# The first channel mix without a stage of its own: woven into the attention rounds, two blocks ahead of the queries

## The chip, the cores and the metric

The kernel runs on all 8 cores of one Trainium2 chip. Each core computes one sequence of the batch (4096 tokens of 1024 numbers) and exchanges nothing with the others. The metric is the device time in microseconds (us) of the slowest core.

## What is computed

One sequence goes through four layers, each with a residual and a layernorm ahead of it (cut to what matters here; softmax, heads and the state-space scan are left out):

```python
def channel_mix(x):                          # x: 4096 x 1024, W_*: 1024 x 1024
    x_prev = shift_down_by_one_token(x)      # zeros ahead of the first token
    xr = mu_r * x + (1 - mu_r) * x_prev
    xk = mu_k * x + (1 - mu_k) * x_prev
    r = sigmoid(xr @ W_r.T)
    k = square(relu(xk @ W_k.T))
    return r * (k @ W_v.T)

x1 = x  + state_space_layer(layernorm(x))
x2 = x1 + channel_mix(layernorm(x1))         # the first mix
x3 = x2 + causal_attention(layernorm(x2))    # 16 heads of 64
y  = x3 + channel_mix(layernorm(x3))         # the second mix, same weights
```

## The kernel before

The 4096 tokens are cut into 8 blocks of 512. The program has stages with a barrier after each: stage 0 and stage A (the state-space layer, x to x1), stage B (the first mix, x1 to x2), and the attention stage (x2 to y). Between the stages x1, x2 and x3 lie in DRAM.

**Stage B** (`pe_b`, `act_b`, `dve_b`, `sp_b`) runs the first mix for the 8 blocks in turn. The three weight matrices are loaded into SBUF once. For one block TensorE (PE) transposes the normalized input (L1251) and runs 64 matmuls of 512 columns for K (L1272), 64 for R (L1287) and 64 for W, the product with W_v (L1302). It ends by writing x2.

**The attention stage** (`pe_f`, `act_f`, `dve_f`, `sp_f`, `pool_f`) has for query block `qm` 8 pairs of heads with 4 qm + 4 key tiles each; one key tile is a step, two steps are a round. So the blocks 0 to 7 have 16, 32, 48, 64, 80, 96, 112 and 128 rounds. In a round PE issues the scores of two steps (L1865), ACT their exponentials (L1989), and PE the products with V (L1891) and the sums (L1897) of the round before. After that the round takes a share of the *side list*: everything else that the stage computes, in one fixed order `SIDE`, made by `side_list` and dealt out to the rounds by `share`, so that each round of a block gets about as many matmuls. The items of a block of tokens `mg` are

- S3, Z3, N3: load the rows of x2, statistics, 1/sigma on ACT, normalize on DVE; T3: transpose on PE, copy on ACT
- QK (8 matmuls), PM (1 matmul): queries and keys with the rotary embedding; V (8 matmuls); keys and values go to DRAM (`kh`, `vh`) and come back pair by pair into `kb` and `vb` (`act_f_load`)
- P: the projection of the attention's output, x2 to x3
- S2, Z2, N2, T2: the same front for the mix, from x3; MX: the two mixed inputs xk and xr (3 DVE instructions for each of 8 chunks); K, R, W: 8 items of 8 matmuls each

All engines and both DMA issuers (SP for loads, POOL for stores) walk the side list in this one order. An item waits in line: when a T3 is not ready, PE stands still, and the attention rounds behind it too. Single buffers (`xn2`, `xk`, `xr`, `kact`, `th`) let one mix follow the other. K waits until all of MX is done. Weights stream from DRAM for each use: 256 KB for a QK or K item (4 slots), 1 MB for four V, P, R or W items (2 slots). The side list's matmuls alternate between two PSUM banks, freed by DVE or ACT.

Where the items stand before: ahead of the first round (the lead-in) BR (the bias row of the projection) and the queries and keys of block 0. In attention block b: the queries and keys of block b + 1, the projection of block b - 1, and second mixes by the table `MIXES_AT`: one each in blocks 2 to 6, two in block 7, and one after the last round. The function `front` puts its 12 items one by one between earlier PE items, so that a front is spread over the items ahead of its T3 or T2.

Of the kernel before, what the change touches and what calls it, by code (L numbers as in the profile page):

```python
# [1197 lines left out]
def signals_b(c):
    for n in ("bwr", "bwk", "bwv"):
        c.s[n] = c.nc.alloc_semaphore(n)  # L1200
    for b in range(8):
        for n in ("bx", "bs"):
            c.s["%s%d" % (n, b)] = c.nc.alloc_semaphore("%s%d" % (n, b))
    c.b = signals(c.nc, "b", "mv ln rs xn tp xev halo dx mix kmm rel ka rmm sig vmm og o")


def sp_b_load(c, e, tag, mg):
    src = c.x1 if tag == 1 else c.x3
    for tt in range(4):
        n = 4 * mg + tt  # L1210
        b = n % 8
        use = 4 * (tag - 1) + n // 8
        if n >= 8:
            e.wait_ge(c.s["bs%d" % b], 16 * use)
        e.dma_start(c.xt[:, b * DM:(b + 1) * DM],
                    src[n * 128:(n + 1) * 128, :]).then_inc(c.s["bx%d" % b], 16)


def sp_b(c, e, tag):
    s = c.s  # L1220
    dst = c.x2 if tag == 1 else c.y_out
    sp_b_load(c, e, tag, 0)
    for mo in range(NCH):
        e.dma_start(c.wk_sb[:, mo * 1024:(mo + 1) * 1024], c.wkb_h[mo]).then_inc(s["bwk"], 16)
    for half in range(2):
        e.dma_start(c.wr_sb[:, half * 4096:(half + 1) * 4096], c.wrb_h[half]).then_inc(s["bwr"], 16)
    for half in range(2):
        e.dma_start(c.wv_sb[:, half * 4096:(half + 1) * 4096], c.wfb_h[half]).then_inc(s["bwv"], 16)
    sp_b_load(c, e, tag, 1)
    for mg in range(NMEGA):  # L1230
        i = (tag - 1) * NMEGA + mg
        for tt in range(4):
            n = 4 * mg + tt
            b = n % 8
            e.wait_ge(c.b.o.sem, 8 * i + 2 * tt + 2)
            e.dma_start(dst[n * 128:(n + 1) * 128, :],
                        c.xt[:, b * DM:(b + 1) * DM]).then_inc(s["bs%d" % b], 16)
        if mg + 2 < NMEGA:
            sp_b_load(c, e, tag, mg + 2)
    for b in range(8):  # L1240
        e.wait_ge(s["bs%d" % b], 16 * 4 * tag)


def pe_b_tp(c, e, tag, mg, tt):

    i = (tag - 1) * NMEGA + mg
    e.wait_ge(c.b.xn.sem, 4 * i + tt + 1)
    if 4 * i + tt >= 2:
        e.wait_ge(c.b.xev.sem, 4 * i + tt - 1)
    for cc in range(NCH):  # L1250
        ins = e.transpose(c.pb["T1" if tt % 2 == 0 else "T2"][:, cc * 128:(cc + 1) * 128],  # L1251
                          c.xnt[:, tt * DM + cc * 128:tt * DM + (cc + 1) * 128], c.idb)
    c.b.tp.up(ins)


def pe_b(c, e, tag):
    s, pb = c.s, c.pb
    for tt in range(4):
        pe_b_tp(c, e, tag, 0, tt)
    for mg in range(NMEGA):  # L1260
        i = (tag - 1) * NMEGA + mg
        bb = (mg % 2) * NCH * 512
        more = mg + 1 < NMEGA
        if mg == 0:
            e.wait_ge(s["bwk"], 128)
        for mo in range(NCH):
            if 8 * i + mo >= 2:
                e.wait_ge(c.b.rel.sem, 8 * i + mo - 1)
            for kc in range(NCH):
                if mo == 0:  # L1270
                    e.wait_ge(c.b.mix.sem, 16 * i + 2 * kc + 1)
                ins = e.matmul(pb["AB"[mo % 2]][:, 0:512],  # L1272
                               c.wk_sb[:, mo * 1024 + kc * 128:mo * 1024 + (kc + 1) * 128],
                               c.xk[:, bb + kc * 512:bb + (kc + 1) * 512],
                               start=(kc == 0), stop=(kc == 7))
            c.b.kmm.up(ins)
            if more and mo >= 6:
                pe_b_tp(c, e, tag, mg + 1, mo - 6)
        if mg == 0:
            e.wait_ge(s["bwr"], 32)  # L1280
        e.wait_ge(c.b.mix.sem, 16 * i + 16)
        for g in range(8):
            tt, half = g // 2, g % 2
            if 8 * i + g >= 2:
                e.wait_ge(c.b.sig.sem, 8 * i + g - 1)
            for kc in range(NCH):
                ins = e.matmul(pb["CD"[g % 2]][:, 0:512],  # L1287
                               c.xr[:, bb + kc * 512 + tt * 128:bb + kc * 512 + (tt + 1) * 128],
                               c.wr_sb[:, half * 4096 + kc * 512:half * 4096 + (kc + 1) * 512],
                               start=(kc == 0), stop=(kc == 7))  # L1290
            c.b.rmm.up(ins)
            if more and g < 2:
                pe_b_tp(c, e, tag, mg + 1, g + 2)
        if mg == 0:
            e.wait_ge(s["bwv"], 32)
        e.wait_ge(c.b.ka.sem, 8 * i + 8)
        for g in range(8):
            tt, half = g // 2, g % 2
            if 8 * i + g >= 2:
                e.wait_ge(c.b.og.sem, 8 * i + g - 1)  # L1300
            for kc in range(NCH):
                ins = e.matmul(pb["EF"[g % 2]][:, 0:512],  # L1302
                               c.kact[:, kc * 512 + tt * 128:kc * 512 + (tt + 1) * 128],
                               c.wv_sb[:, half * 4096 + kc * 512:half * 4096 + (kc + 1) * 512],
                               start=(kc == 0), stop=(kc == 7))
            c.b.vmm.up(ins)
# [141 lines left out]

# [809 lines left out]
```

## Time and profile before

| what | us |
|---|---|
| median of the timed runs (2 runs: 4562.77 and 4612.72) | 4587.74 |
| the profiled execution | 4353.96 |
| its span on the core shown (core 7), first to last instruction | 4352.4 |
| shortest span of the 8 cores | 4329.4 |

The two timed runs lie about 5% above the profiled execution; all stretches below are of the profiled one. Its mean granted TensorE clock is 0.925 to 0.931 of 2.4 GHz on the eight cores. Over the span PE is busy 84%, DVE 54%, ACT 52% and the DMA engines between 0.2 and 0.7 by slice. "Busy" of PE counts pipelined matmuls, whose modelled ends overlap; a row's mean of 380 ns for 512 columns is not what one adds.

### The profile page before, as it was taken

How to read it: one execution, taken by the hardware profiler on the slowest of the kernel's cores; microseconds unless marked ns; L12 is line 12 of the kernel's file. 1: busy time of each engine (PE TensorE's matmuls, PEld its weight loads, DVE VectorE, ACT ScalarE, POOL GpSimd, SP SyncE). 2: the span in 40 equal slices, each digit the busy share in tenths (PEclk: the TensorE clock that was granted, in tenths of full speed). 3: DMA queues.
4: the chain of work that ended last, by engine and by line, in shares of the span. 5: the costliest groups of instructions: out<-in, count | busy, mean ns of one | idle time of the engine just before them, and what ended most of it. 6: DMA issues, size and time to landing. Idle time of an engine off the chain costs nothing.

```text
span 4352.4 us, 71680 instructions; the slowest of 8 cores (4329.4 to 4352.4 us)
## 1 busy us (share of the span) xinstructions
PE 3664.9 (84%) x21546; PEld 1590.1 (37%) x21546; DVE 2357.7 (54%) x3698; ACT 2280.8 (52%) x2990; POOL 298.0 (7%) x381
## 2 busy tenths in 40 slices
PE   4478898897988986888776878989899998999996
PEld 3234454453444542333322333333333332333332
DVE  6577566574675745666455646564644434442424
ACT  3356456463564611222122345567676786878881
POOL 1101001010010110000011001010000000000000
PEclk9899999998999977888887999999999999999997
DMA  7575424335332203112334444545444343343324
GB/s 206 162 224 136 104 94 102 92 91 109 100 94 85 74 30 135 68 73 78 107 114 138 125 143 135 196 142 190 128 161 152 133 165 137 108 158 141 126 103 149
DMA packets 185930, 545.24 MB, mean 125 GB/s; under 512 B 29472, under 2 KB 42912, under 8 KB 174112
## 3 DMA queue, kind: packets, MB, share of 16 engines
q1 hardware_dynamic: 144688, 386.09, 26.6%
q0 software_dynamic: 22448, 79.06, 7.2%
q10 hardware_dynamic: 18432, 75.51, 5.5%
q8 instruction: 197, 3.23, 0.3%
q14 instruction: 165, 1.35, 0.1%
HBM read 453.42 MB, written 119.01 MB: 132 GB/s over the span
## 4 chain that ended last, share of the span: by engine, by line
PE 36%; DVE 4%; issue 4%; ACT 3%; DMA 3%; ACTq 0%; DVEq 0%; POOL 0%; SPq 0%; POOLq 0%
PE pA L1891 6%; PE pT L1803 5%; PE pB L1897 5%; PE pEF L1865 3%; PE pCD L1865 3%; PE pT L1833 3%; PE pT L1816 3%; PE pT L1820 2%; ACT pt L1989 2%; PE pT L1826 2%; PE pT L1810 2%; DVE tr L2049 1%; DMA vh<-vst 1%; DVE t L2064 1%; DMA vb<-vh 1%
## 5 line engine op out<-in xcount | busy, mean ns | idle before, releaser
L1989 ACT ACTIVATE pt<-pEF,ebias 128x1024 bf16<-128x1024 f32 x576 | 616.0, 1070 | 610.1 <-PE pEF L1865 340.8
L1989 ACT ACTIVATE pt<-pCD,ebias 128x1024 bf16<-128x1024 f32 (+1 forms) x576 | 585.5, 1016 | 0.1
L1891 PE MATMUL pA<-pt,vb 128*64 128x512 bf16 (+3 forms) x2304 | 441.4, 381 | 4.6 <-DVE yraw L2139 1.2
L770 PE MATMUL pA<-xnb,winm 128*128 128x512 bf16 x1152 | 324.4, 432 | 127.2 <-DMA winm<-winb_h 55.7
L1897 PE MATMUL pB<-pt,ones 128*64 128x512 bf16 (+3 forms) x2304 | 424.6, 370 | 0.0
L1051 DVE SCALAR_TENSOR_TENSOR acc<-xs,convw_sb,acc 128x512 f32<-128x512 bf16 x384 | 328.1, 854 | 54.1 <-ACT acc L964 25.3
L1803 PE MATMUL pT<-xn,wsm 128*128 128x512 bf16 x1024 | 272.5, 403 | 57.0 <-DVE t L2064 51.9
L980 ACT ACTIVATE M<-pCD 128x1024 bf16<-128x1024 f32 x128 | 131.0, 1023 | 289.4 <-PE pCD L827 288.9
L1865 PE MATMUL pEF<-q,kb 64*128 64x512 bf16 (+1 forms) x1152 | 224.0, 385 | 60.0 <-DMA vb<-vh 47.8
L770 PE MATMUL pB<-xnb,winm 128*128 128x512 bf16 x1024 | 244.8, 382 | 0.2 <-ACT sz L1013 0.2
L1865 PE MATMUL pCD<-q,kb 64*128 64x512 bf16 (+2 forms) x1152 | 214.4, 366 | 28.4 <-ACT pt L1989 24.5
L2145 DVE RECIPROCAL den<-den 128x256 f32<-128x256 f32 x128 | 220.2, 1736 | 28.7 <-ACT den L1976 28.6
L744 POOL TENSOR_TENSOR tmpS<-Sst,tab 128x512 f32<-128x512 f32 x128 | 142.8, 1116 | 1222.8 <-DVE Sst L1113 1209.1
L1891 PEld LDWEIGHTS pA<-pt,vb 128*64 128x64 bf16 x2304 | 132.5, 110 | 235.2 <-issue 172.9
L770 PEld LDWEIGHTS pA<-xnb,winm 128*128 128x128 bf16 x1152 | 115.8, 107 | 280.7 <-issue 195.4
L2049 DVE TENSOR_SCALAR tr<-pT,battn_sb 128x512 bf16<-128x512 f32 x128 | 95.9, 749 | 208.1 <-PE pT L1803 152.8
L1113 DVE TENSOR_TENSOR Sst<-tmpS,pT 128x512 f32<-128x512 f32 x128 | 87.1, 680 | 170.8 <-PE pT L856 170.7
L2139 DVE CAST yraw<-pA 128x512 bf16<-128x512 f32 x64 | 44.2, 690 | 248.7 <-PE pB L1897 248.6
L973 ACT ACTIVATE xs<-acc 128x512 bf16<-128x512 f32 x128 | 81.6, 637 | 179.2 <-DVE xs L1055 179.0
L1803 PEld LDWEIGHTS pT<-xn,wsm 128*128 128x128 bf16 x1024 | 90.5, 101 | 213.4 <-issue 141.2
L1865 PEld LDWEIGHTS pEF<-q,kb 64*128 64x128 bf16 x1152 | 56.5, 93 | 295.3 <-issue 293.4
L1897 PEld LDWEIGHTS pB<-pt,ones 128*64 128x64 bf16 x2304 | 134.5, 112 | 54.3 <-issue 4.3
(217 smaller groups left out, 6393.2 us busy)
## 6 DMA issues: line engine op xcount, KB each, us to landing
winm<-winb_h SPq DMA_DIRECT2D x238, 256.0 KB, 2.6
xa<-x SPq DMA_DIRECT2D x64, 512.0 KB, 5.3
wsm<-wqkb_h SPq DMA_DIRECT2D x128, 256.0 KB, 3.3
xb<-x SPq DMA_DIRECT2D x64, 512.0 KB, 7.4
wbg<-wpb_h SPq DMA_DIRECT2D x18, 1024.0 KB, 6.8
g<-win_l SPq DMA_DIRECT2D x34, 512.0 KB, 7.1
xtm<-x SPq DMA_DIRECT2D x32, 512.0 KB, 6.1
xrt<-x SPq DMA_DIRECT2D x32, 512.0 KB, 3.4
```

What stands on the lines that cost most here:

```text
L744: c.a.tmp.up(e.tensor_mul(v3(c.tmpS[:, (i % 2) * 512:(i % 2 + 1) * 512], 8, 64), v3(c.Sst[:, hg * 512:(hg + 1) * 512], 8, 64), colrep(c.ta ...
L770: ins = e.matmul(bank[:, 0:512], winm(c, i)[:, kc * 128:(kc + 1) * 128], c.xnb[:, kc * 512:(kc + 1) * 512], start=(kc == 0), stop=(kc == 7))
L980: c.a.E.up(e.activation(c.M[:, (n % 3) * 1024:(n % 3 + 1) * 1024].rearrange("p (h q t) -> p h q t", h=2, q=4), c.pb["CD"].rearrange("p (q ...
L1051: c.dve_own.up(e.scalar_tensor_tensor(acc, raw[:, tap:tap + 512], c.convw_sb[:, cc * 4 + 3 - tap:cc * 4 + 4 - tap], acc, ALU.mult, ALU.add))
L1803: ins = e.matmul(bank, w[:, kc * 128:(kc + 1) * 128], c.xn3[:, kc * 512:(kc + 1) * 512], start=(kc == 0), stop=(kc == 7), skip_group_check ...
L1816: ins = e.matmul(bank, w[:, kc * 128:(kc + 1) * 128], c.xk[:, kc * 512:(kc + 1) * 512], start=(kc == 0), stop=(kc == 7), skip_group_check= ...
L1865: ins = e.matmul(banks[:, half * 512:half * 512 + n], c.kb[rows, slot + kt * 128:slot + (kt + 1) * 128], qs[rows, off:512], start=True, st ...
L1891: e.matmul(c.pb["A"][64 * half:64 * half + 64, off:512], c.vb[:, slot + kt * 128 + 64 * half:slot + kt * 128 + 64 * half + 64], c.pt[:, pt ...
L1897: ins = e.matmul(c.pb["B"][64 * half:64 * half + 64, off:512], c.ones64, c.pt[:, pt + half * 512:pt + half * 512 + 512 - off], start=(kt = ...
L1989: c.f.exp.up(e.activation(out, banks, AF.Exp, bias=c.ebias[:, 1:2], scale=0.125))
L2049: c.f.df.up(e.tensor_scalar(tr2, side_bank_f(c, it)[:, 0:512], c.battn_sb[:, g:g + 1], None, ALU.add))
L2145: c.f.rd.up(e.reciprocal(d, d))
```

## The change

Stage B and its functions are gone; the attention stage starts after stage A. The mixes have numbers 0 to 15: 0 to 7 are the first mix of blocks 0 to 7 (x1 to x2), 8 to 15 the second (x3 to y). Buffers and counters follow the order in which mixes stand in the side list (`TURN`, `PREV`); the last column of a block, which the next block's shift needs, is kept in a small tile `hal` of its own for each of the two mixes.

The new side list: the lead-in holds the mixes 0 and 1, then the queries and keys of block 0, then BR. Attention block b holds the projection of b - 1 and the queries and keys of b + 1 as before, and behind them mix b + 2 (b up to 5). The second mixes are at `{5: [8], 6: [9, 10], 7: [11, 12, 13, 14], POST: [15]}`, before at `{2: [0], 3: [1], 4: [2], 5: [3], 6: [4], 7: [5, 6], POST: [7]}`. Counted from `SIDE`, the matmuls of 512 columns beside the attention's own are

| stretch | before | after |
|---|---|---|
| stage B | 1536 | none |
| lead-in | 226 | 610 |
| block 0, 1 | 208, 280 | 400, 472 |
| blocks 2, 3, 4 | 472 each | 472 each |
| block 5, 6, 7 | 472, 472, 456 | 664, 664, 840 |
| after the last round | 264 | 264 |

The core of the diff:

```diff
-    with ExitStack() as st:
-        tiles_b(c, st, 1)
-        signals_b(c)
-        with nc.Block() as block:
-            block.tensor(lambda e: pe_b(c, e, 1))
...
-MIXES_AT = {2: [0], 3: [1], 4: [2], 5: [3], 6: [4], 7: [5, 6], POST: [7]}
+
+MIXES_AT = {5: [8], 6: [9, 10], 7: [11, 12, 13, 14], POST: [15]}
...
+        mixes[blk] = [0, 1] if blk == PRE else [blk + 2] if blk + 2 < NMEGA else []
+        mixes[blk] += MIXES_AT.get(blk, [])
+        units = [(kind, mi, g) for mi in mixes[blk] for kind in "KRW" for g in range(8)]
         if blk == PRE:
-            units = [("BR", 0, 0), ("BR", 0, 1)] + qkv_units(0)
+            units += qkv_units(0) + [("BR", 0, 0), ("BR", 0, 1)]
         else:
-            units = qkv_units(blk + 1) if blk + 1 < NMEGA else []
-            for mg in MIXES_AT.get(blk, ()):
-                units += [(kind, mg, g) for kind in "KRW" for g in range(8)]
+            units = (qkv_units(blk + 1) if blk + 1 < NMEGA else []) + units
...
-        if blk + 1 <= NMEGA - 1:
-            todo.append((("T3", blk + 1, 0), front("3", blk + 1), None))
...
+        if blk + 1 <= NMEGA - 1 and blk != PRE:
+            todo.append((("T3", blk + 1, 0), front("3", blk + 1), ("W", blk + 1, 7)))
...
-            src = c.x2 if kind == "S3" else c.x3
-            if kind == "S2":
-                e.wait_ge(s["xs%d" % g], 16 * (GROUP["P", mg] + 1))
...
+            src = c.x2 if kind == "S3" else c.x1 if mg < 8 else c.x3
+            if kind == "S3":
+                e.wait_ge(s["xs%d" % g], 16 * (GROUP["W", mg] + 1))
+            elif mg >= 8:
+                e.wait_ge(s["xs%d" % g], 16 * (GROUP["P", mg - 8] + 1))
```

The third argument of a `todo` entry is the item behind which its front must stay: a front 3 now stays behind the last W item of the mix that makes its x2, and SP's load of an S3 waits for POOL's store of those rows (`xs`).

Two places in the order of the instructions. DVE at the seam of attention blocks 2 and 3, before; `xntF` is the normalized input of the front for block 4's queries (N3), and it stands between the W items of mix 2 (`ogF`, `xb`) and the closing work of a head pair (`den`, `yraw`):

```order
L2118 SCALAR_TENSOR_TENSOR ogF<-th,pT 128x512
L2122 SCALAR_TENSOR_TENSOR xb<-ogF,xb 128x512
L2038 TENSOR_SCALAR xntF<-xa,mvF,rsF 128x1024
L2118 SCALAR_TENSOR_TENSOR ogF<-th,pT 128x512
L2122 SCALAR_TENSOR_TENSOR xb<-ogF,xb 128x512
L2038 TENSOR_SCALAR xntF<-xa,mvF,rsF 128x1024
L2118 SCALAR_TENSOR_TENSOR ogF<-th,pT 128x512
L2122 SCALAR_TENSOR_TENSOR xb<-ogF,xb 128x512
L2139 CAST yraw<-pA 128x512
L2145 RECIPROCAL den<-den 128x256 x2
```

The same seam of the changed kernel: L1860 and L1864 are the last W item of mix 4 (`ogF`, `xb`), behind it the closing of a pair, and then the whole front of block 4's queries (lines L1763 to L1774):

```order
L1860 SCALAR_TENSOR_TENSOR ogF<-th,pT 128x512
L1864 SCALAR_TENSOR_TENSOR xb<-ogF,xb 128x512
L1881 CAST yraw<-pA 128x512
L1763 BN_STATS st12F<-xa 128x6
L1764 BN_STATS st12F<-xa 128x6
L1766 BN_AGGR mvF<-st12F 128x2
L1763 BN_STATS st12F<-xa 128x6
```

Before, the front of a block stood spread among other work; now nothing of DVE's stands between the last W item and the statistics but one copy, and none of the four normalizations is done before that W item.

PE at the same seam in the changed kernel: the last 14 W matmuls, the block's last rounds of attention (`q,kb` are scores, `pt,vb` and `pt,ones` products and sums), and the first transposes (L1526) of the next front:

```order
L1555 MATMUL pT<-wbg,kactF 128x512 x14
L1594 MATMUL pEF<-q,kb 128x256 x2
L1600 MATMUL pEF<-maskb,idb 128x128 x2
L1594 MATMUL pCD<-q,kb 128x128 x2
L1600 MATMUL pCD<-maskb,idb 128x128 x2
L1620 MATMUL pA<-pt,vb 64x512 x2
L1626 MATMUL pB<-pt,ones 64x512 x2
L1620 MATMUL pA<-pt,vb 64x384 x2
L1626 MATMUL pB<-pt,ones 64x384 x2
L1594 MATMUL pEF<-q,kb 128x512 x2
L1594 MATMUL pCD<-q,kb 128x512 x2
L1620 MATMUL pA<-pt,vb 64x256 x2
```

In both kernels four transposes of x2 follow in the next block's first two rounds; what moved is that their input now comes out of the W matmuls on top.

## Rows read from the trace of the kernel before

**Rows 1.** Busy time by stretch: the mix stage, the lead-in, blocks 0, 1, 2, 5, 6, 7, the end
```profile
core 7: us, PE busy (x) PEld busy (x) DVE busy (x) ACT busy (x) POOL busy (x), PEclk, DMA share, GB/s
1648.00:2131.00 483.00, 391.05 (x1792) 176.56 (x1792) 294.59 (x521) 127.24 (x190) 0.00 (x0) 0.86 0.23 83
2131.00:2237.60 106.60, 63.92 (x264) 24.80 (x264) 54.81 (x101) 13.46 (x29) 15.71 (x25) 0.85 0.51 163
2237.60:2379.70 142.10, 92.82 (x490) 37.34 (x490) 76.45 (x108) 37.24 (x60) 11.72 (x18) 0.79 0.41 123
2379.70:2538.50 158.80, 127.53 (x760) 49.10 (x760) 86.68 (x120) 70.24 (x92) 13.99 (x22) 0.92 0.45 136
2538.50:2758.10 219.60, 196.79 (x1180) 75.56 (x1180) 128.66 (x193) 119.33 (x149) 15.27 (x25) 0.96 0.45 143
3263.60:3557.40 293.80, 272.69 (x1756) 98.68 (x1756) 129.76 (x193) 219.51 (x245) 14.64 (x24) 0.99 0.42 145
3557.40:3891.80 334.40, 309.28 (x1980) 109.80 (x1980) 143.78 (x218) 255.16 (x280) 14.64 (x24) 0.97 0.38 138
3891.80:4238.00 346.20, 325.77 (x2094) 112.91 (x2092) 105.77 (x145) 280.94 (x296) 6.39 (x12) 0.99 0.35 127
4238.00:4352.40 114.40, 68.17 (x297) 28.93 (x296) 53.44 (x85) 13.71 (x23) 4.80 (x9) 0.78 0.42 148
```
**Rows 2.** Waits of PE in the mix stage (1648 to 2131 us): total, times, longest
```profile
PE pT L1251 <- DVE xntB L1379: 44.0, 7, 20.8
PE pEF L1302 <- DVE og L1445: 27.5, 7, 4.2
```
**Rows 3.** Timeline, start of the mix stage: start, us, engine, line, operation
```profile
1658.79 0.69 DVE L1367 BATCH_NORM_STATS2 st12B<-xtB 128x6 f32<-128x512 f32 x1 [9.96 <-DMA xtB<-x]
```
**Rows 4.** Timeline, lead-in of the attention stage
```profile
2151.08 0.62 PE L1797 MATMUL pT<-idb,xntF 128*128 128x128 bf16 x8
```
**Rows 5.** Waits of PE in the lead-in and blocks 0 and 1 (2131 to 2540 us)
```profile
PE pEF L1865 <- DMA vb<-vh: 47.8, 6, 11.9
...
PE pT L1842 <- DMA wbg<-wpb_h: 15.9, 1, 15.9
```
**Rows 6.** Groups of DVE by form, block 5: busy us, mean ns | idle before
```profile
L2038 DVE TENSOR_SCALAR xntF<-xa,mvF,rsF 128x1024 bf16<-128x1024 f32 x8 | 6.5, 807 | 0.0
L2090 DVE SCALAR_TENSOR_TENSOR xkF<-dxF,muk_sb,xn2F 128x512 bf16<-128x512 bf16 x8 | 6.0, 752 | 0.8
...
L2106 DVE TENSOR_SCALAR relF<-pT 128x512 bf16<-128x512 f32 x8 | 5.5, 692 | 26.2 <-PE pT L1816 26.0
...
L2118 DVE SCALAR_TENSOR_TENSOR ogF<-th,pT 128x512 f32<-128x512 bf16 x8 | 5.5, 686 | 33.7 <-PE pT L1826 33.7
...
L2108 DVE TENSOR_TENSOR kactF<-relF 128x512 bf16<-128x512 bf16 x8 | 3.4, 425 | 0.8
L2088 DVE TENSOR_TENSOR dxF<-xn2F 128x512 bf16<-128x512 bf16 x8 | 3.3, 412 | 0.0
```
**Rows 7.** Exponentials (L1989) in mix rounds, blocks 3, 5, 7: ACT busy (count), PEclk, DMA
```profile
2911.80:2997.10 85.30, 50.99 (x52) 1.00 0.55 184
3444.70:3555.80 111.10, 78.62 (x79) 1.00 0.46 156
3934.20:4236.50 302.30, 232.07 (x228) 0.99 0.34 125
```
**Rows 8.** Timeline after the last block: from the last projection to the first K matmul
```profile
4262.19 0.39 PE L1837 MATMUL pT<-brow,onesrb 1*128 1x512 bf16 x1
...
4273.74 0.69 DVE L2027 BATCH_NORM_STATS2 st12F<-xa 128x6 f32<-128x512 f32 x1
...
4278.75 1.01 PE L1797 MATMUL pT<-idb,xntF 128*128 128x128 bf16 x8 [0.52 <-ACT xn2F L1941]
...
4296.31 4.00 PE L1816 MATMUL pT<-xkF,wsm 128*128 128x512 bf16 x9 [16.55 <-DVE xrF L2092]
```
**Rows 9.** Timeline, ACT in the first round of block 1
```profile
2382.15 1.95 ACT L1935 COPY xn<-pT 128x1024 bf16<-128x1024 bf16 x2
```

More of the change, by code:

```diff
@@ L1198, in signals_b @@
[L1198 to L1216, printed above, removed]
@@ L1219, in sp_b @@
[L1219 to L1241, printed above, removed]
@@ L1244, in pe_b_tp @@
[L1244 to L1306, printed above, removed]
@@ L1496, in side_list @@
         todo = []
-        if blk + 1 <= NMEGA - 1:
-            todo.append((("T3", blk + 1, 0), front("3", blk + 1), None))
-        for mg in MIXES_AT.get(blk, ()):
-            todo.append((("K", mg, 0), front("2", mg) + [("T2", mg, tt) for tt in range(4)]
-                         + [("MX", mg, cc) for cc in range(8)], ("P", mg, 7)))
+        if blk + 1 <= NMEGA - 1 and blk != PRE:
+            todo.append((("T3", blk + 1, 0), front("3", blk + 1), ("W", blk + 1, 7)))
+        for mi in mixes[blk]:
+            todo.append((("K", mi, 0), front("2", mi) + [("T2", mi, tt) for tt in range(4)]
+                         + [("MX", mi, cc) for cc in range(8)],
+                         ("P", mi - 8, 7) if mi >= 8 else None))
+        if blk == PRE:
+            todo.append((("T3", 0, 0), front("3", 0), ("W", 0, 7)))
         for before, items, after in todo:
@@ L1568, in side_tables @@
 def side_tables():
-    unit, af, df, ln, small, big, group, res = {}, {}, {}, {}, {}, {}, {}, {}
+    unit, af, df, ln, small, big, group, res, mixes = {}, {}, {}, {}, {}, {}, {}, {}, []
     na = nd = 0
@@ L1592, in side_tables @@
             res[it] = len(res) + 1
-    return unit, af, df, ln, small, big, group, res
-UNIT, AFN, DFN, LNI, SMALL, BIG, GROUP, RESN = side_tables()
+        if kind == "MX" and g == 0:
+            mixes.append(mg)
+    return unit, af, df, ln, small, big, group, res, mixes
+UNIT, AFN, DFN, LNI, SMALL, BIG, GROUP, RESN, MIXES = side_tables()
+TURN = {m_: i_ for i_, m_ in enumerate(MIXES)}
+PREV = dict(zip(MIXES[1:], MIXES))
 UNITS = sorted(UNIT, key=UNIT.get)
@@ L1664, in signals_f @@
         c.s[n] = nc.alloc_semaphore("f_" + n)
-    c.f = signals(nc, "f", "one u s pv exp af df mv ln rs nm t1 rope dx mix halo ka res yc ds rd y")
+    c.f = signals(nc, "f", "one u s pv exp af df mv ln rs nm t1 rope dx mix hl halo ka res yc ds rd y")
 def side_bank(c, it):
@@ L1813, in pe_f_side @@
         if k0 == 0:
-            e.wait_ge(c.f.mix.sem, 16 * mg + 16)
+            e.wait_ge(c.f.mix.sem, 16 * TURN[mg] + 16)
         for kc in range(k0, k1):
```

211 lines of the change are left out of this document (36 added, 175 removed).

## The prediction

> **What bounds the kernel now.** Read the busy times by stretch first [rows 1]. From 2538 us on PE is busy 90 to 94% at a granted clock of 0.96 to 0.99: attention with side work is bound by PE. ACT comes closest in block 7 (280.9 of 346.2 us). Three stretches are not at PE's pace: the mix stage (391 of 483 us busy, clock 0.86), the lead-in (64 of 107, 0.85) and block 0 (93 of 142, 0.79). The waits say why. In the mix stage PE waits 44.0 us for the normalized input, 20.8 of them at the start, and 27.5 for the residual's buffers [rows 2]; each block takes 483/8 = 60 us for 192 matmuls, which are 41 us at 2.4 GHz (512 columns, 0.213 us each). The lead-in waits 15.9 us for the bias row's weights, and the first blocks wait 47.8 us in six pieces for values that come back from DRAM [rows 5].
>
> So PE's work is only moved, and the question is what a mix costs where it stands now.
>
> **The head: from stage A's last matmul (1648) to the first scores (2237).** Before 589.6 us [rows 1]. After:
>
> - Statistics can start at 1658.8, as they do now [rows 3]: the first mix has the same input in either kernel. Four statistics (1.5 us each: two of 0.69 and a short one) and four normalizations of 0.81 [rows 6] are 9.3 us. From the last normalization to K the end of the kernel shows the same chain: statistics 3 at 4273.74, normalized 4 us later, K at 4296.31 [rows 8], so 18.7 us. First K at 1687. PE has idled and K starts at the low level of 1.2 GHz (9 matmuls in 4.00 us, 0.44 each [rows 8]): 1.5 us more.
> - Mix 0, with the front of mix 1 woven in. K: DVE has 8 x (0.69 + 0.43 + gaps, 1.3) plus four statistics and a normalization, 17 us against PE's 14. R: PE, 14 + four transposes, 17. W: DVE has per item the residual (2 x 0.69 + gaps = 1.65) and one MX (0.41 + 2 x 0.75 = 1.9): 8 x 3.5 = 28 against PE's 14. Sum 62.
> - Mix 1: K 14, R 14, W with the front of the queries 18. Sum 46.
> - Queries and keys of block 0: from 2151.1 [rows 4] to 2229.7 as now, 78.6. BR stands behind them, 6 us, under which the values' way through DRAM (6.8 us) lies; its own wait for weights (15.9 [rows 5]) is gone, since they load early. 7 us.
> - 4 us for weights: each 1 MB serves 6.9 us of PE, and both mixes stream 12 MB in 108 us.
>
> 1687 + 1.5 + 62 + 46 + 78.6 + 7 + 4 = 1886 against 2237: **351 us less**.
>
> **The blocks: what six mixes cost there.**
>
> - Block 0: 16 rounds of attention at 1.5 us, 400 matmuls (85), eight transposes with copies (6), the waits inside the rotary chain (PE for DVE, some 2 us for each two QK, about 25), mix and clock losses (13), leftover of the load waits (4): 157. Before 142.1, of which 29 were waits for values [rows 5]. **+17**.
> - Block 1 gets the side work that block 2 has (472), with 16 rounds fewer: 219.6 - 16 x 1.5 = 195.6, and 3 for denser work. Before 158.8 [rows 1]. **+40**. Its 11.9 us wait at the end [rows 5] goes, as keys of block 2 are done halfway through.
> - Blocks 2 to 4: the same work. 0.
> - Blocks 5 to 7. What one matmul adds to a round is read from mix rounds, two exponentials each [rows 7]: 191 matmuls on 26 rounds (7.35 each) 3.28 us; 191 on 39.5 (4.84) 2.81; 368 on 114 (3.23) 2.65. The slope is 0.10 us a matmul at the thin end, where ACT's two exponentials and the rest fill part of the round, and 0.187 above. Block 7 goes from 368 to 752 matmuls on 114 rounds (6.6): 3.14 x 114 = 358 + eight transposes 6 - 302 = +62. Block 5, 192 more at 0.187 and four transposes: +39. Block 6, thinner: +34. **+135**.
> - Mixes back to back (in blocks 5 and 7): MX falls into the W items of the mix before, 3.5 us of DVE per item against 3.6 of PE; with the closing of pairs a little over. **+12**, between 0 and 30.
>
> **The new wait.** Blocks 1 to 5 begin with T3 of rows whose x2 comes out of the last W items of the block before, one round without side work between. The order shows the whole front between. The end of the kernel has this chain with P in W's place [rows 8]: last P matmul 4262.6, statistics of the last quarter 4273.7, last transposes done 4279.8, so 17 us; W has one DVE instruction more, 18. ACT stands behind it with two exponentials and two copies per round (1.95 for two copies [rows 9]), so the fourth copy ends 20 us after W. Without the wait it would be 1.6 + 2 x 4.0 = 9.7 us. Excess 10.5; about 1.5 for PE at the low level afterwards, and 1 for other transfers: 13. Queued behind T3 on PE are the next scores, behind Z3 on ACT the exponentials, behind S3 on DVE the closing of the pair; SP holds P's weights. Bounds: 6 (tile 0's rows leave three items earlier) and 22 us (the row as it stands, with full queues). 5 x 13 = **+65**.
>
> Sum: -351 + 17 + 40 + 135 + 12 + 65 = -82; 4354 - 82 = **4272 us** by the profiled execution. The timed runs are 5.4% over it (4588/4354 = 1.054), and no row tells which of the two scales the changed kernel's runs will have; I take the runs': 4272 x 1.054 = **4500**. A measurement here can tell about 2%, 87 us on the profile's scale, and the forecast lies right at that.
>
> PE's clock is the point where a rule stands against this. The rows show 0.96 to 0.99 granted where PE is densest [rows 1] and 1.00 or 0.99 in the mix rounds [rows 7], with all eight cores at it; the low values stand where PE idled. By that the denser blocks cost nothing extra. The Trainium skill (TensorE: Matmul & The Clock Gate, Part 1, its note on a peak-current limiter) says that a die goes to 13/16 of the clock once three of its cores run dense matmuls; by that page blocks 5 to 7, some 1110 us, would take up to 250 more. The trace does not bear it out.
>
> **The rivals.**
>
> 1. *The front's waits are small.* For it: the first quarter's rows leave early, rounds of attention lie between. Against: PE, ACT and DVE pass the front in one order. Waits of 0 to 4 us: 4272 - 55 = 4217 or less, 4443 in runs.
> 2. *The waits are large.* Full DMA queues at the seams (0.45 busy) and pairs closing late: 22 us each, and 30 for back-to-back mixes: 4272 + 45 + 18 = 4335, 4568 in runs, no change.
> 3. *Slower: a matmul in a late block costs its whole share.* In block 2 side work takes 219.6 - 48 x 1.5 = 147 us for 472 matmuls, 0.31 each, waits in chains included. If the 768 added in blocks 5 to 7 cost that and not 0.18, they cost 238, +103: 4375, 4610 in runs. It decides from 0.28 a matmul. Against it: mix items have no rotary chain, and block 3's mix rounds show 0.19.
> 4. *The granted clock falls under denser PE work.* Were the mean of blocks 5 to 7 that of the mix stage (0.86 [rows 1]), their 1110 us would take 1110 x (0.98/0.86 - 1) = 155 more: 4427, 4665 in runs. Against it: dense stretches have the highest clocks here.
>
> That the change does not do what it says is excluded by the order: stage B is gone and its items stand in the rounds.
>
> **Chances.** Forecast (profile scale 4225 to 4310, 4452 to 4541 in runs) 0.52; rival 1 0.16; rival 2 0.18; rival 3 0.08; rival 4 0.06. Faster by over 2% takes rival 1 and a little over half of the forecast: 0.45. Within 2%: the rest of it, rival 2 and rival 3: 0.48. Slower by over 2%: rival 4 and the worst of 3: 0.07. The range has to hold both scales, so it is wide: from 4240 (the forecast's part on the profile's scale) to 4590 (rival 2 in runs).
>
> **What would show it.** Right: first scores near 1886; blocks 0 and 1 near 157 and 198; block 7 near 408; at the starts of blocks 1 to 5 one wait of PE at T3 of about 10 us for DVE's `xntF`, and SP waiting for stores of x2; no wait for `vb` at block 2; K/W of the lead-in waiting for DVE. Wrong: first scores later than 1920 (weights too slow), mix rounds in block 7 over 3.3 us, waits at the seams under 5 or over 20 us, or a granted clock in blocks 5 to 7 under 0.95.

## The result, and the profile after

| | median, us | runs |
|---|---|---|
| before | 4375.89 (4350.35 to 4741.23) | 42 |
| after | 4341.25 (4328.03 to 4768.01) | 43 |

Ratio 0.996, 95% interval 0.9946 to 0.9973: the change makes the kernel 0.4% faster, 17 us, where 82 us of 4354 (1.9%) were forecast. Of the 42 runs of before 22 lie at 4350 to 4378 us and of the 43 of the changed kernel 27 at 4328 to 4373, on the scale of the profiles; the others, among them the two shown ahead of the change, were granted a lower clock on one die or both for long, about as often in either kernel, and the ratios leave them out.

The spans of the changed kernel on four of its cores:

```profile
core 0: 4347.8 us, clock 0.920
...
core 3: 4346.8 us, clock 0.918
...
core 6: 4309.2 us, clock 0.932
core 7: 4324.7 us, clock 0.931
```

Cores 0 to 3 show stretches at a granted clock of 0.81, which the last section comes to. So all that follows is read on core 7, or is a mean over the cores without such a stretch (all eight of most kernels, four of the changed kernel, x1_load and ahead3_br).

Busy time by stretch on core 7, from stage A's end: lead-in, blocks 0, 1, 2, 5, 6, 7, the end:

```profile
core 7: us, PE busy (x) PEld busy (x) DVE busy (x) ACT busy (x) POOL busy (x), PEclk, DMA share, GB/s
1640.00:1893.80 253.80, 169.08 (x746) 70.39 (x744) 142.01 (x250) 41.75 (x75) 19.57 (x33) 0.87 0.50 170
1893.80:2068.50 174.70, 133.49 (x712) 56.68 (x710) 110.19 (x166) 47.60 (x73) 13.63 (x22) 0.88 0.43 137
2068.50:2274.40 205.90, 175.15 (x988) 69.44 (x988) 129.53 (x194) 84.03 (x115) 15.23 (x25) 0.92 0.50 156
2274.40:2507.70 233.30, 197.01 (x1178) 75.53 (x1176) 129.54 (x194) 117.62 (x146) 15.77 (x26) 0.93 0.48 159
3035.80:3395.80 360.00, 322.80 (x1980) 117.76 (x1980) 180.65 (x284) 235.73 (x276) 16.77 (x28) 0.95 0.46 162
3395.80:3772.70 376.90, 347.23 (x2204) 125.85 (x2202) 186.39 (x294) 270.31 (x303) 16.78 (x28) 0.98 0.43 153
3772.70:4206.70 434.00, 405.92 (x2538) 147.24 (x2536) 189.52 (x294) 312.41 (x344) 10.64 (x20) 0.99 0.43 160
4206.70:4324.70 118.00, 68.10 (x304) 29.05 (x300) 53.81 (x87) 13.71 (x23) 4.79 (x9) 0.79 0.44 152
```

The first scores come at 1893.8 instead of 2237.6 [rows 1]. From there each block is longer than its row of before: 174.7 for 142.1, 205.9 for 158.8, 233.3 for 219.6, 360.0 for 293.8, 376.9 for 334.4, 434.0 for 346.2. In means over cores:

| stretch | before | after | difference | forecast |
|---|---|---|---|---|
| stage A's last matmul to first exponential | 586.9 | 245.0 | -342 | -351 |
| block 0 | 136.5 | 171.8 | +35 | +17 |
| block 1 | 158.3 | 206.1 | +48 | +53 |
| blocks 2 to 4 | 727.2 | 763.0 | +36 | +39 |
| blocks 5 to 7 | 972.3 | 1173.7 | +201 | +160 |
| the end | 114.5 | 117.4 | +3 | 0 |

That is -19; with stage A, which is 4 us shorter here, 4339 becomes 4317. (The forecast column has the 13 us of the seam wait in each of blocks 1 to 5, and the 12 for mixes back to back in blocks 5 to 7.)

### The profile page after: what moved, and what is told of

The parts are those of the page before. It is cut to its first block, busy times and chain, and to the rows that moved or that the text cites. A ratio compares the mean times of both kernels' runs of the same rounds, so it can differ in the third digit from the quotient of the medians.

```text
span 4347.8 us, 72107 instructions; the slowest of 8 cores (4309.2 to 4347.8 us)
## 1 busy us (share of the span) xinstructions
PE 3617.1 (83%) x21174; PEld 1575.3 (36%) x21546; DVE 2405.2 (55%) x3777; ACT 2262.8 (52%) x2978; POOL 314.0 (7%) x413
## 4 chain that ended last, share of the span: by engine, by line
PE 40%; DVE 8%; issue 6%; ACT 4%; DMA 3%; DVEq 0%; ACTq 0%; POOL 0%; SPq 0%; another core or an unknown queue 0%; POOLq 0%
PE pT L1532 5%; PE pT L1545 5%; PE pA L1620 5%; PE pT L1549 5%; PE pB L1626 4%; PE pEF L1594 4%; PE pT L1555 3%; ACT pt L1719 3%; PE pT L1562 3%; PE pCD L1594 2%; PE pT L1539 2%; DVE tr L1785 1%; DVE xrF L1835 1%; DVE t L1800 1%; DVE den L1887 1%
## 5 line engine op out<-in xcount | busy, mean ns | idle before, releaser
L762 PE MATMUL pA<-xnb,winm 128*128 128x512 bf16 x1093 | 313.8, 434 | 129.8 <-DMA winm<-winb_h 54.3
L1545 PE MATMUL pT<-xkF,wsm 128*128 128x512 bf16 x977 | 246.4, 396 | 58.6 <-DVE xrF L1835 49.7
L1549 PE MATMUL pT<-wbg,xrF 128*128 128x512 bf16 x976 | 245.0, 390 | 18.0 <-ACT th L1682 11.2
L1555 PE MATMUL pT<-wbg,kactF 128*128 128x512 bf16 x983 | 241.5, 387 | 19.2 <-DVE ogF L1860 12.1
L1594 PE MATMUL pCD<-q,kb 64*128 64x512 bf16 (+2 forms) x1152 | 213.8, 367 | 12.4 <-ACT pt L1719 11.8
L1860 DVE SCALAR_TENSOR_TENSOR ogF<-th,pT 128x512 f32<-128x512 bf16 x128 | 87.4, 683 | 184.8 <-PE pT L1555 177.4
L1848 DVE TENSOR_SCALAR relF<-pT 128x512 bf16<-128x512 f32 x128 | 88.2, 689 | 180.3 <-PE pT L1545 168.3
```

Of the source, the lines that this page charges most:

```text
L762: ins = e.matmul(bank[:, 0:512], winm(c, i)[:, kc * 128:(kc + 1) * 128], c.xnb[:, kc * 512:(kc + 1) * 512], start=(kc == 0), stop=(kc == 7))
L1545: ins = e.matmul(bank, w[:, kc * 128:(kc + 1) * 128], c.xk[:, kc * 512:(kc + 1) * 512], start=(kc == 0), stop=(kc == 7), skip_group_check= ...
L1549: ins = e.matmul(bank, c.xr[:, kc * 512 + tt * 128:kc * 512 + (tt + 1) * 128], w[:, kc * 512:(kc + 1) * 512], start=(kc == 0), stop=(kc == ...
L1555: ins = e.matmul(bank, c.kact[:, kc * 512 + tt * 128:kc * 512 + (tt + 1) * 128], w[:, kc * 512:(kc + 1) * 512], start=(kc == 0), stop=(kc ...
L1594: ins = e.matmul(banks[:, half * 512:half * 512 + n], c.kb[rows, slot + kt * 128:slot + (kt + 1) * 128], qs[rows, off:512], start=True, st ...
```

## The experiments

**The seam wait (x1_front, x1_load, p_weave, k_first).** PE's waits in the changed kernel, blocks 1 to 4 (2068.5 to 3035.8) and, behind the dots, block 5 (3035.8 to 3395.8): total, times, longest:

```profile
PE pT L1526 <- DVE xntF L1774: 47.6, 8, 13.4
PE pT L1532 <- DVE t L1800: 28.6, 23, 3.9
PE pT L1536 <- DVE tr L1785: 27.1, 24, 2.1
...
PE pT L1526 <- DVE xntF L1774: 11.7, 2, 9.1
```

The first row is blocks 1 to 4, two waits each, the last is block 5: 59.3 us at T3, which did not exist before. The other two rows are the rotary chain. One seam, blocks 2 and 3, on PE, then DVE and ACT (start, us, engine, line):

```profile
2505.50 0.28 PE L1594 MATMUL pEF<-q,kb 64*128 64x256 bf16 x2
...
2518.95 1.01 PE L1526 MATMUL pT<-idb,xntF 128*128 128x128 bf16 x8 [10.70 <-DVE xntF L1774]
2521.31 1.01 PE L1526 MATMUL pT<-idb,xntF 128*128 128x128 bf16 x8 [1.34 <-DVE xntF L1774]
2522.25 0.61 PE L1594 MATMUL pEF<-q,kb 64*128 64x512 bf16 x2
```

```profile
2506.68 0.69 DVE L1864 SCALAR_TENSOR_TENSOR xb<-ogF,xb 128x512 f32<-128x512 f32 x1 [0.17 <-DVE ogF L1860]
...
2509.04 0.68 DVE L1763 BATCH_NORM_STATS2 st12F<-xa 128x6 f32<-128x512 f32 x1
...
2513.82 0.69 DVE L1763 BATCH_NORM_STATS2 st12F<-xa 128x6 f32<-128x512 f32 x1 [3.19 <-DMA xa<-x]
...
2516.36 0.69 DVE L1763 BATCH_NORM_STATS2 st12F<-xa 128x6 f32<-128x512 f32 x1 [0.94 <-DMA xa<-x]
...
2518.00 0.81 DVE L1774 TENSOR_SCALAR xntF<-xa,mvF,rsF 128x1024 bf16<-128x1024 f32 x1
```

```profile
2510.71 1.28 ACT L1657 ACT_TABLE_LOAD   x1 [0.37 <-DVE mvF L1766]
...
2512.39 0.20 ACT L1660 ACTIVATE rsF<-rsF 128x1 f32<-128x1 f32 x1
```

The last W matmul ends at 2505.5, DVE's residual at 2507.4, the second of the four tiles of rows is back from DRAM at 2513.8, and PE starts its transposes at 2518.95. Those transposes need the first tile alone, whose statistics stand at 2509.04 and whose 1/sigma (ACT, L1660) is done at 2512.6; but `front` puts its normalization behind the statistics of tiles 2 and 3, and DVE keeps the order, so it comes at 2518.00, 5.4 us later. The wait is 10.7 us, and the scores behind it run at half the clock for three microseconds (0.61 us for two against 0.38).

```diff
-            todo.append((("T3", blk + 1, 0), front("3", blk + 1), ("W", blk + 1, 7)))
+            todo.append((("T3", blk + 1, 0), front("3", blk + 1), None))
...
-            src = c.x2 if kind == "S3" else c.x1 if mg < 8 else c.x3
+            src = c.x1 if kind == "S3" or mg < 8 else c.x3
```

> The changed kernel, but the fronts of the queries (S3) read their rows from x1 and not from x2, so they wait for no W item of the first mix; the front is spread among earlier items again (its output is not the reference's: attention sees x1). Theory (the wait at the seams eats the gain): PE's waits at T3 in blocks 1 to 5, 7 to 12 us each and 50 in sum, go, and blocks 1 to 5 get 8 to 13 us shorter each: 4335 - 55 = 4280 us, ratio to the kernel before 0.983. Rival (the engines are bound by the work itself and the wait only fills slack that comes back as other waits): less than 15 us gained, ratio above 0.992.

Measured: 4290.79 us, ratio 0.9844 (0.9823 to 0.9865). Blocks 1 to 5 are 5.1, 12.1, 12.3, 10.8 and 11.1 us shorter, 51 together; PE's wait for `xntF` is no longer in the list of these blocks. So the seam wait is worth 51 us in its blocks. Block 0 is 6.6 us longer in this variant (why was not traced), so that some 45 arrive in the time, near the 55 of the theory and far from the rival's 15. x1_load has only the second half of the edit: the load no longer waits for the store, the front stays where it is.

> As x1_front, but the front stays in line behind the last W item: only the way of x2 through DRAM is gone, so the rows lie in SBUF when DVE comes to them (attention sees x1). If the wait is the way through DRAM: nearly all of the 55 us come back, 4285. If it is half the way and half DVE's 9.5 us of statistics and normalization standing in one piece: PE still waits 4 to 5 us at each T3, 4310 us.

Measured: no ratio could be had; on cores 4 to 7 of its profile the blocks 1 to 5 together are 16 us shorter than in the changed kernel. PE's row for blocks 1 to 4 of this variant, core 7:

```profile
PE pT L1524 <- DVE xntF L1772: 31.6, 8, 6.8
```

31.6 for 47.6; with the 8.2 us of block 5 it is 39.8 for 59.3. The way through DRAM is about a third of the 51 us; the rest is the front standing in one piece behind the last W item. That is closer to the expectation of half and half than to the one that put nearly all on DRAM.

Two variants keep the dependence and put other work between W and T3. p_weave lets the projection go ahead of T3:

```diff
-                lead = 4 if blk + 1 < NMEGA else 2 if blk < POST else 0
+                lead = 2 if blk + 1 == NMEGA else 0
...
-            todo.append((("T3", blk + 1, 0), front("3", blk + 1), ("W", blk + 1, 7)))
+            todo.append((("T3", blk + 1, 0), front("3", blk + 1), ("P", blk - 1, 0) if blk else ("W", 1, 7)))
```

> The changed kernel with one thing altered in the order: in blocks 1 to 6 the projection P of the block before stands ahead of the front of the queries, and the front is woven among P's items (output as the reference). P has its inputs long before, so PE, ACT and DVE have work while x2 of the last W items goes through DRAM. Seam theory: the waits at T3 of blocks 1 to 5 shrink from 7 to 12 us to 0 to 3, 45 us gained on the changed kernel, 4335 - 45 = 4290, as much as with x1 in place of x2. Rival (DVE's in-order statistics now hold up P's own evacuation, so the wait only moves from T3 to P): blocks 1 to 5 within 3 us of the changed kernel's, 4330.

k_first puts the K items of the block's mix first, so that W ends earlier:

```diff
-            units = (qkv_units(blk + 1) if blk + 1 < NMEGA else []) + units
+            n = 8 if blk + 2 < NMEGA else 0
+            units = units[:n] + (qkv_units(blk + 1) if blk + 1 < NMEGA else []) + units[n:]
```

> The changed kernel with the order of items in blocks 0 to 5 altered: the eight K items of mix b + 2 first (the projection after four of them), then the queries and keys of b + 1, then R and W (output as the reference). Eight K and eight P items now stand between the last W and T3, so the front's wait has cover, and no mix is added to the lead-in. Seam theory: blocks 1 to 5 lose their 11 us waits, 4335 - 50 = 4285, a little under the version three blocks ahead (4290 to 4303). Rival, from the version with P ahead of the front: MX now falls into the W items of the mix before in every block (3.5 us of DVE each against 2.5 to 3.6 of PE), and DVE's delay shows at the block's end: 4310 to 4340.

p_weave: 4376.3 us, ratio 1.0031 (1.0002 to 1.006); blocks 3, 4, 6 are 5, 12 and 18 us longer than in the changed kernel. That is worse than its rival, which had 4330. k_first: 4351.7 us, ratio 0.9958 (0.9921 to 0.9994), nothing against the changed kernel, as its rival had it; its blocks 1 to 5 are 16 us shorter together, and the lead-in (6.7) and block 0 (8.6) give 15 back. PE's waits in blocks 1 to 4, p_weave first, k_first after it:

```profile
PE pT L1562 <- DVE xb L1870: 15.0, 3, 6.5
PE pEF L1594 <- ACT pt L1719: 9.3, 5, 6.8
```

```profile
PE pT L1563 <- DVE yraw L1895: 16.1, 4, 4.1
PE pT L1556 <- DVE ogF L1861: 8.7, 5, 2.9
PE pT L1550 <- ACT th L1683: 8.6, 8, 2.4
```

In neither is `xntF` among the large waits. The projection has become late in its place: it waits for its residual or for the closing of the last pair (`yraw`), which had been ready under the stall. In these two orders the wait moved to another item; the rows shown do not account for all of p_weave's 40 us.

**What a mix costs in a late block (drop2, drop56).** Both leave second mixes out:

```diff
-MIXES_AT = {5: [8], 6: [9, 10], 7: [11, 12, 13, 14], POST: [15]}
+MIXES_AT = {5: [8], 6: [9, 10], 7: [11, 14], POST: [15]}
```

> The changed kernel without the mixes 12 and 13 (second mix of blocks 4 and 5, whose rows of the output stay unwritten): block 7 has 456 side matmuls again. It prices two mixes in block 7 on one kernel. By the prediction's slope (0.187 us a matmul above 4.8 per round, 0.10 below) block 7 falls from 434 to 370 us. If PE pays its full pace for every matmul (0.216, nothing absorbed by waits of a thin round) plus the transposes and 3 us at each seam of two mixes: 434 - 92 = 342.

Measured: block 7 falls from 435.9 to 344.7, 91.2 us for two mixes, 45.6 each. Core 7, block 7 of drop2:

```profile
3767.50:4112.70 345.20, 324.50 (x2090) 112.50 (x2088) 105.89 (x147) 281.51 (x296) 6.39 (x12) 0.99 0.35 129
```

Against the changed kernel's row, 434.0 us with 405.92 busy: 88.8 us of span, of which PE's busy time is 81.4. So almost all of it is PE's own work, and nothing of a mix hid in the rounds of attention. The theory of the full pace had 342 us for this block, the prediction's slope 370.

```diff
-MIXES_AT = {5: [8], 6: [9, 10], 7: [11, 12, 13, 14], POST: [15]}
+MIXES_AT = {6: [8], 7: [11, 12, 13, 14], POST: [15]}
```

> Leaves out the mixes 9 and 10: block 5 has none (472 matmuls of side work, as before the change), block 6 has one (472), block 7 its four. Theory (a mix costs PE its full 0.216 us per matmul plus transposes and seam wherever it stands in blocks 5 to 7, 45.6 us as in block 7): block 5, 360 us in the changed kernel, falls to about 314, less the seam of two mixes; block 6, 377, falls to about 334 (back-to-back pair gone as well); block 7 stays at 434. Together 85 to 91 us, span near 4240. Rival (the predicted thin rounds: part of the mix hides in the rounds of fewer matmuls, 39 and 34 us): block 5 321, block 6 343, together 73. A difference between the two blocks would show how much the rounds of attention absorb.

Blocks 5 and 6 of drop56, core 7:

```profile
3026.40:3327.00 300.60, 273.61 (x1756) 99.04 (x1754) 130.24 (x194) 217.79 (x243) 14.64 (x24) 0.97 0.41 141
3327.00:3668.60 341.60, 309.39 (x1980) 110.22 (x1978) 152.74 (x236) 258.69 (x289) 14.65 (x24) 0.96 0.40 143
```

In means block 5 is 58.6 us shorter than in the changed kernel and block 6 35.1; block 7 stays (435.0). The sum, 93.7, is 47 per mix and over both expectations; the split fits neither. Block 6 of drop56 begins with a wait that the changed kernel does not have there:

```profile
PE pT L1526 <- DVE xntF L1774: 9.6, 2, 7.5
```

since no mix 8 stands between W of mix 7 and that front any more. Without it block 6 would be 45 us shorter. Of the 59 us of block 5, 49 are PE's busy time (322.80 against 273.61), which is more than the mix's matmuls because the stretch has a granted clock of 0.95 for 0.97: PE was at the low level for 34 us of it, without the mix for 17. The others are waits, among them 3.5 us more in the rotary chain and the 2.2 of the back-to-back pair. Why the low level lasts longer there was not traced.

**Block 0 (mix2_lead, ahead3).** mix2_lead takes mix 2 out of block 0 into the lead-in and leaves the rest:

```diff
-        mixes[blk] = [0, 1] if blk == PRE else [blk + 2] if blk + 2 < NMEGA else []
+        mixes[blk] = [0, 1, 2] if blk == PRE else [blk + 2] if 0 < blk < NMEGA - 2 else []
```

> The changed kernel with mix 2 in the lead-in and none in block 0; all else as it is. It prices one mix in block 0 against one in the lead-in. If block 0 is overfull (its rotary chain exposed, its share of 400 matmuls on 16 rounds costs 60 us more than before's 208): lead-in +50, block 0 -45, and the wait at block 1's start gone (-7 to -17): 4335 - 10 = 4325. If a mix costs its matmuls and no more in block 0 (41 us and transposes): 4335 or slightly more. The waits for values inside block 0, 19 to 29 us before the change, should come back in part.

Measured: 4366.91 us, ratio 1.0012 (1.0 to 1.0023). The lead-in is 66.7 us longer (245.0 to 311.7), where I expected 50, and block 0 is 34.2 shorter. So mix 2 costs 34 us in block 0 (41 with the 6.7 us by which block 1 gets shorter without its seam wait), and 66 in the lead-in, where DVE's part of it (residual, gate and the next MX) is not under attention. Sizes by which I was wrong here: a mix in the lead-in with the next one's front woven in is the 62 us of my own sum for mix 0.

ahead3 moves every first mix one block further ahead:

```diff
-        mixes[blk] = [0, 1] if blk == PRE else [blk + 2] if blk + 2 < NMEGA else []
+        mixes[blk] = [0, 1, 2] if blk == PRE else [blk + 3] if blk + 3 < NMEGA else []
```

> The changed kernel with the first mix three blocks ahead in place of two: mixes 0, 1, 2 in the lead-in, mix b + 3 in block b (up to 4). Each front then has a whole mix between it and the W items that it needs. Seam theory: the five waits go (-55), the lead-in grows by one mix (+50), block 5 loses one (-45): 4335 - 50 = 4285. Rival (the price of a mix is what counts, not the seams): about 4340.

Measured: 4303.08 us, ratio 0.986 (0.9841 to 0.988): it leaves nothing out and beats both kernels, by 1.4% and 1.0%. The third mix costs 66 us in the lead-in; blocks 1 to 5 give back 5.5, 10.7, 11.8, 10.3 and 67.4 us (block 5 loses its second mix), and block 7 2.6; block 0 is 4.3 us longer. In all the spans are 36 us shorter, where the seam theory had 50: the mix in the lead-in was put at 50 us. Lead-in and block 5 of ahead3, core 7:

```profile
1640.00:1954.10 314.10, 212.01 (x945) 88.68 (x942) 182.37 (x322) 57.38 (x100) 21.95 (x37) 0.88 0.51 176
3054.70:3346.40 291.70, 271.49 (x1754) 98.58 (x1752) 129.83 (x194) 219.51 (x244) 14.65 (x24) 0.99 0.43 148
```

Block 5 is again what it was before the change (293.8, [rows 1]), its front stands spread, and its clock is 0.99. The wait for `xntF` is gone from the list of blocks 1 to 5, at a true dependence, which x1_front had shown only by taking it away.

**Mixes back to back (short_xr).** The mix writes 8 of 512 columns of `xr`, and R reads `xk` instead:

```diff
-        c.f.mix.up(e.scalar_tensor_tensor(c.xr[:, g * 512:(g + 1) * 512], dx,
-                                          c.mur_sb[:, g:g + 1], before, ALU.mult, ALU.add))
+        c.f.mix.up(e.scalar_tensor_tensor(c.xr[:, g * 512:g * 512 + 8], dx[:, 0:8],
+                                          c.mur_sb[:, g:g + 1], before[:, 0:8], ALU.mult, ALU.add))
```

> The changed kernel with the second mixed input cut to 8 of 512 columns, and the R matmuls reading xk in its place (the output is not the reference's): DVE has some 0.65 us less for each MX item, PE the same work. If MX on DVE holds up the places where two mixes follow each other: the lead-in 5 us shorter before the first K and 5 more in the W items of mix 0, K's waits at the three such places of block 7 (8.5 us) and some in blocks 5 and 6 gone, 5 more before mix 15: 25 us, 4310. If DVE's share is hidden everywhere except at the two bare chains (first and last mix): 10 us.

Measured: 4305.34 us, ratio 0.989 (0.9784 to 0.9997). Lead-in 6.4 us shorter, block 5 3.5, block 7 8.8, end 5.1. PE's wait for MX in block 7, changed kernel and then this one:

```profile
PE pT L1545 <- DVE xrF L1835: 8.5, 3, 4.9
```

```profile
PE pT L1545 <- DVE xrF L1835: 3.4, 1, 3.4
```

In means the span is 27 us shorter; the theory had 25. Back to back costs 8.5 us in block 7 and 2.2 in block 5: near the 12 of the forecast.

**Function tables of ACT (no_tanh, before_no_tanh).** Tanh becomes Exp in either kernel:

```diff
-                               AF.Tanh, bias=0.0, scale=0.5))
+                               AF.Exp, bias=0.0, scale=0.5))
```

> The changed kernel with ACT's tanh in the R items replaced by the exponential (the gate r is wrong in the output). The attention stage's 43 table loads of 1.28 us, which tanh, the logarithm of the fronts and the exponential force on each other, go down to one or two; PE's work is the same. In block 7 each R phase begins with gaps of PE of 1.8 to 2.2 and 0.6 us before scores, behind such a load. Theory (the loads are a part of what a mix costs in blocks 5 to 7): 3 to 4 us less per mix, block 7 436 - 14 = 422, blocks 5 and 6 7 less each, 4335 - 35 = 4300. Rival (loads lie in ACT's slack): block 7 within 3 us of 436, 4330.

> The kernel before with the same exchange in its attention stage (8 mixes there, 26 table loads; the mix stage keeps its sigmoid). If the loads cost 3 to 4 us per mix that shares rounds with attention, it gains 20 to 28 us, and the difference to the changed kernel without tanh shows that the change has exposed the loads of six more mixes (16 to 24 us of the missing gain). Rival: within 5 us of the kernel before.

Table loads in the whole changed kernel that belong to fronts and gates:

```profile
L1657 ACT ACT_TABLE_LOAD x22 | 28.2, 1283 | 68.4 <-DVE mvF L1766 68.2
L1682 ACT ACT_TABLE_LOAD x22 | 28.2, 1283 | 52.1 <-PE pT L1549 51.9
```

Without them (one is left) the changed kernel takes 4308.79 us, ratio 0.9888 (0.9857 to 0.9919). Blocks 5, 6 and 7 are 5, 7 and 14 us shorter. In the kernel before blocks 5 to 7 become 2, 7 and 6 us shorter (no ratio could be had; all eight blocks together 19 us, in the changed kernel 22). So loads cost the blocks of either kernel some 20 us, and the theory that the change exposes the loads of six more mixes, 16 to 24 us, is not borne out. Block 7, which now has four tanh phases for two, gains 8 us more without them than before: that is part of the price of its mixes, not a term beside it.

**The bias row (br_last, k_first_br, ahead3_br).** br_last is the kernel before with BR moved alone:

```diff
-            units = [("BR", 0, 0), ("BR", 0, 1)] + qkv_units(0)
+            units = qkv_units(0) + [("BR", 0, 0), ("BR", 0, 1)]
```

> The kernel before with one part of the change: BR, the bias row of the projection, behind the queries and keys of block 0 in place of ahead of them. The 15.9 us wait for its weights goes, T3 starts when the front is ready (about 8 us earlier than 2151), and BR's 6 us lie under the way of the last values through DRAM (6.8): 8 + 6 = 14 us gained by block 0's start, ratio 0.997. Rival: the lead-in is bound by the V weights and the transfers, and less than 5 us come.

Measured: 4363.53 us, ratio 0.9999 (0.9985 to 1.0012): nothing, though the wait of 15.9 us [rows 5] is gone. PE's waits in its lead-in:

```profile
PE pT L1797 <- DVE xntF L2038: 15.8, 2, 14.5
...
PE pEF L1865 <- DMA vb<-vh: 4.4, 1, 4.4
PE pT L1842 <- DMA wbg<-wpb_h: 3.7, 1, 3.7
```

Counted from stage A's last matmul, the first transposes start 13.5 us earlier than in the kernel before and the last V matmuls end 8 us earlier. Behind them BR with its own wait of 3.7 us takes 9.6 us of PE, and the values come only 4.4 us after it: the tail of the lead-in costs what its head has won. At the head of the changed kernel's lead-in PE waits for the front anyway, and BR fills that wait: k_first_br (k_first with BR first) and ahead3_br (ahead3 with BR first).

> As k_first, with BR ahead of everything in the lead-in, where PE has nothing to do for some 35 us until the first K: BR's 6 us and the 3 us that it waits for its second half of weights, now behind V, leave the path, and the wait for the values' way through DRAM (7 us) stands bare: 3 to 5 us less than k_first. Rival (BR's two loads of 1 MB delay the first mix's rows or K weights in SP's queue): 5 us more.

> The mixes three blocks ahead, and the bias row of the projection back at the head of the lead-in, where its weights load while stage A ends and its matmuls fill PE's wait for the first statistics. Computes the reference's output. Theory (as between the two variants with K first: lead-in 5 us shorter, nothing given back): lead-in 311 to 306 us, span and time 5 us less than with the bias row last, 4298 us, ratio near 0.985. Rival (as in the kernel before with the bias row moved alone: nothing): same time as without it, ratio 0.986.

Lead-in 251.6 to 246.5 us and 311.1 to 307.0, as expected; in the timed runs that is too little to see (ratio 0.9943, 0.9904 to 0.9983, against k_first's 0.9958; of ahead3_br no ratio could be had).

## Why the prediction was wrong

The direction was right, and so were the seam wait, the bare head and the back-to-back waits; the price of a mix in the late blocks was wrong, and the gain was between a fifth and a third of what was forecast. By its steps, the changed kernel on core 7:

```profile
1684.36 6.64 PE L1545 MATMUL pT<-xkF,wsm 128*128 128x512 bf16 x24 [16.50 <-DVE xrF L1835]
...
1749.02 15.47 PE L1545 MATMUL pT<-xkF,wsm 128*128 128x512 bf16 x64 [4.33 <-DVE xrF L1835]
...
1796.76 0.61 PE L1526 MATMUL pT<-idb,xntF 128*128 128x128 bf16 x8
...
1882.36 1.89 PE L1571 MATMUL pT<-wbg,bvb 128*1 128x512 bf16 x8
...
1892.78 0.61 PE L1594 MATMUL pEF<-q,kb 64*128 64x512 bf16 x2 [1.25 <-DMA vb<-vh]
```

- *The head*: right within 9 us. First K at 1684 (1687), mix 0 64.7 us (62), mix 1 47.7 (46), queries and keys 85.6 (78.6), BR and values 10.4 (7). The first MX waits and W's `ogF` rows are DVE's, as argued.
- *Block 0*: +17 forecast, +35 measured. The terms add up to 157, which is 15 over 142.1 and not 17. The rotary chain was not undersized: on core 7 PE waits 10.3 and 6.5 us for it, where 25 were booked. Undersized were the load wait, 12.0 us in one piece for `vb` at block 1, booked at 4, and PE's own time: 133.5 us busy at a granted clock of 0.88, where rounds, matmuls and transposes were 115 and mix and clock losses 13.
- *Block 1, and blocks 2 to 4*: +53 and +39 forecast with their seams, +48 and +36 measured.
- *The seam wait*: 5 x 13 = 65 forecast, 51 by x1_front in the blocks. The mechanism, place and DVE's part in it are as the order had shown.
- *Back to back*: 12 forecast, 10.7 by PE's rows in the changed kernel.
- **Blocks 5 to 7: this step failed.** It priced the added matmuls at 0.10 us each where rounds are thin and 0.187 above, from the slope between mix rounds of blocks 3, 5 and 7 [rows 7], and came to 135 us for four mixes, 34 each. drop2 and drop56 measured 45.6 and 47 each. The slope compared rounds of different blocks, and took it that ACT's exponentials left PE idle for part of a thin round. The waits say otherwise: in block 7 PE waits for the exponentials `pt` only 11.8 us before and 9.8 us in the changed kernel by the largest rows, shown below this list. And rounds of different blocks differ at the same number of matmuls: with 7.36 a mix round takes 3.46 us in block 5 of the changed kernel, where block 3 of before had 3.28 with 7.35. Within block 7, measured from the first score of a round to that of the next, the 106 mix rounds of before that hold no transposes last 2.65 us in the mean with 3.4 matmuls each, and the 99 of the changed kernel 3.41 us with 7.06. That is 0.21 us a matmul, the pace of PE itself (64 R matmuls in the lead-in take 13.97 us, 0.216 each with the last one's modelled end left out). So 192 matmuls make 41.5 us and 32 transposes 2.4; the other 2 of the 45.6 are not separated. A mean round over 3.3 us in block 7 was one of the prediction's own signs of being wrong. The part of rival 3 that said so (a matmul costs its whole share) was right, its price of 0.31 was not: 45.6/192 is 0.24.
- *The clock*: blocks 5 to 7 are granted 0.95, 0.98 and 0.99 on core 7; rival 4 did not come on that die. On cores 0 and 1 of the other the clock fell for a part of block 7 (below).
- *The scale*: I took the two timed runs' (1.054 over the profile). That was a choice without a row behind it; the profile's scale was the common one. That 4341 lies between 4240 and 4590 is no merit of the forecast, since this range spans both scales; on the profile's it had 4225 to 4310, and most of the changed kernel's runs lie near 4335.
- *Rival 2* had 4335 on that scale, by luck: its terms, 22 us for each seam and 30 for mixes back to back, measured 51 us for five seams and 10.7 us in all.

PE's waits for the exponentials in block 7, before and changed:

```profile
PE pCD L1865 <- ACT pt L1989: 6.6, 12, 0.6
PE pEF L1865 <- ACT pt L1989: 5.2, 5, 2.7
...
PE pEF L1594 <- ACT pt L1719: 5.7, 3, 2.2
...
PE pCD L1594 <- ACT pt L1719: 4.1, 8, 0.6
```

The expected gain was 82 us. Block 0 took 18 of it, the late blocks 41, the head 9, the end 3; blocks 1 to 4 gave 8 back, and stage A was 4 shorter: 23 stay. A mix costs 66 us as the last of a lead-in, 60 in the stage of before (483/8), 46 or 47 in a late block (35 to 59 in blocks 5 and 6 taken alone), 34 in block 0. A mix moved from the stage to a late block wins 14 us, and the 51 us of waits at the seams are worth more than three of them.

## What to carry to other kernels

Work moved under other work costs its full time on the engine that bounds: read that engine's waits in the stretch it moves to, and count as hidden only what they sum to; a slope between stretches of different make is no price. Where PE does wait, as in block 0 with its load and chain waits, a mix came for less than its own 44 us (34, or 41 with its effect on block 1); in the late blocks it did not. In a fixed order, a consumer needs a distance from its producer of at least the whole chain between them: here three blocks ahead instead of two brought 1.0%, the entire change 0.4%.
